# A graph layer's second attention and the keys behind it: output and x tiles moved into the first layer's score memory, first normed tiles and key biases loaded during the second layer

### What does this kernel compute?

```python
xn = _layernorm(x)
# graph part: 4 heads of 192, then 2 heads of 96
out1 = gat_conv(layer_norm(xn, norm_g, norm_b), src, dst, W1, a_src1, a_dst1, b1, H1, C1, N)
out2 = gat_conv(out1, src, dst, W2, a_src2, a_dst2, b2, H2, C2, N)
graph = concatenate([xn, out2], axis=-1) @ Wu + bu
# mixer part: linear attention on its own norm of xn
qkv = (layer_norm(xn, ln1_w, ln1_b) @ qkv_w + qkv_b)
k = elu(k) + 1.0
kv = einsum('bhsd,bhse->bhde', k, v)
# ... queries, projection, MLP
x = x + graph + mixer
x = x + experts(_layernorm(x))
```

### What was edited?

The second layer's outputs (`out2`, `o2h`, `o2l`) and the x tiles (`xw`, three instead of two) move from area RX, where X_hi and X_lo come next, to area RW, over the first layer's scores (`ssb`). SyncE issues the x tiles after the last slopes of layer one, and the first two normed tiles and the key biases after its last gather. A store to `xg_d` is waited for one tile later than before. The last steps of layer two are written out and mixed with the first two tiles of the keys: the last output's transposes go to another bank, the second tile's transposes and the last output product stand behind token tile 0, and the token tiles use the two PSUM slots in the other order. GpSimd waits for the stores at its tile 4, ahead of the key weights that take the place of the x tiles.

```diff
@@ areas
-                  + [("G2_", ...), ("ssb2_", ...), ("rr0_", ...), ("out2_0", [TP, H2 * C2], fp32),
-                     ("out2_1", [TP, H2 * C2], fp32), ("o2h", [C2, H2, TP + 1], f32r), ("o2l", [C2, H2, TP + 1], f32r),
-                     ("xw0", [TP, D], fp32), ("xw1", [TP, D], fp32)],
+                  + [("G2_", ...), ("ssb2_", ...), ("rr0_", ...)],
         RW = area(pages("wu", range(KT)),
                   [(f"sm{q}", [TP, N], fp32) for q in range(3)] + [("ssb", [TP, H1, N], fp32)],
+                  [(f"sm{q}_", [TP, N], fp32) for q in range(3)] + [("out2_0", [TP, H2 * C2], fp32), ("out2_1", [TP, H2 * C2], fp32),
+                   ("o2h", [C2, H2, TP + 1], f32r), ("o2l", [C2, H2, TP + 1], f32r), ("xw0", [TP, D], fp32), ("xw1", [TP, D], fp32),
+                   ("xw2", [TP, D], fp32)],
@@ PSUM
+        def out2_bank(t):
+            return (pb[0:C2, 2, :], pa[0:C2, 0, :])[t == NT - 1]
@@ SyncE
-            sp.wait_ge(*at("ssb2_ev", NT))
+            sp.wait_ge(*at("at_st", STEPS1))
             for s in range(2):
                 sp.wait_ge(*at(f"wt_out{s}", 16 * NT // 2))
-            for t in range(2):
-                sp.dma_start(RX[f"xw{t}"][:], wt_d[t]).then_inc(sem(f"xw_in{t}"), 16)
+            for t in range(3):
+                sp.dma_start(RW[f"xw{t}"][:], wt_d[t]).then_inc(sem(f"xw_in{t}"), 16)
+            sp.wait_ge(*at("at_o", STEPS1))
+            for t in range(2):
+                xs_load(t)
+            ... (the four loads of kvb, from below)
             for t in range(-3, NT):
                 if t + 5 < NT:
                     count_loads(NT + t + 5)
                 if t < 0:
                     continue
+                if t == NT - 1:
+                    xs_load(2)
                 sp.wait_ge(*at("xg_ev", t + 1))
-                sp.dma_start(xg_d[t], RX[f"xw{t % 2}"][:]).then_inc(sem(f"xg_out{t % 2}"), 16)
-                if t + 2 < NT:
-                    sp.wait_ge(*at(f"xg_out{t % 2}", 16 * (t // 2 + 1)))
-                    sp.dma_start(RX[f"xw{t % 2}"][:], wt_d[t + 2]).then_inc(sem(f"xw_in{t % 2}"), 16)
-            ... (the four loads of kvb)
-            for t in range(NT):
-                xs_load(t)
+                sp.dma_start(xg_d[t], RW[f"xw{t % 3}"][:]).then_inc(sem(f"xg_out{t % 3}"), 16)
+                if 1 <= t < NT - 2:
+                    sp.wait_ge(*at(f"xg_out{(t - 1) % 3}", 16 * ((t - 1) // 3 + 1)))
+                    sp.dma_start(RW[f"xw{(t - 1) % 3}"][:], wt_d[t + 2]).then_inc(sem(f"xw_in{(t - 1) % 3}"), 16)
+            for t in range(2, NT):
+                if t > 2:
+                    xs_load(t)
                 if 2 <= t < 2 + KT:
                     kv_load(1, t - 2)
@@ TensorE
-            for i in range(STEPS1, STEPS + 7):
+            for i in range(STEPS1, STEPS):
                 ...
-            pe.wait_ge(*at("at_n", STEPS))
+            gather(STEPS - 1)
             mix_back(0)
-            mix_back(1)
-            pe.wait_ge(*at("xg_ev", NT))
+            out2_back(NT - 2)
+            out2_wu(NT - 3)
+            out2_back(NT - 1)
+            out2_wu(NT - 2)
             for n in range(2 * NT):
                 g, t = divmod(n, NT)
                 if g == 0:
                     pe.wait_ge(*at("xm_lo", t + 1))
+                if n == 1:
+                    pe.wait_ge(*at("xg_ev", NT))
                 if n >= 2:
                     pe.wait_ge(*at("kv_ev", n - 1))
-                token_tile(wide(pb, n % 2), t, X, kvw[g], [kv_page(g, k) for k in range(KT)]).then_inc(sem("kv_mm"), 1)
+                token_tile(wide(pb, (n + 1) % 2), t, X, kvw[g], [kv_page(g, k) for k in range(KT)]).then_inc(sem("kv_mm"), 1)
+                if n == 0:
+                    mix_back(1)
+                    out2_wu(NT - 1)
                 if n:
                     kv_product(n - 1)
                 if n + 2 < NT:
                     mix_back(n + 2)
@@ GpSimd
                 if t == 2:
                     pool.wait_ge(*at("at_tr", 3 * STEPS))
+                if t == 4:
+                    pool.wait_ge(*at("wb_mm", NT))
+                    for s in range(3):
+                        pool.wait_ge(*at(f"xg_out{s}", 16 * len(range(s, NT, 3))))
@@ ScalarE, behind the steps of layer two
+            divided(STEPS - 2)
+            divided(STEPS - 1)
+            out2_high(NT - 2)
             x_out(0)
+            out2_high(NT - 1)
             x_out(1)
@@ VectorE, behind the steps of layer two
-            for s in range(2):
-                dve.wait_ge(*at(f"xg_out{s}", 16 * NT // 2))
+            denominator(STEPS - 2)
+            denominator(STEPS - 1)
+            out2_low(NT - 2)
+            graph_out(NT - 3)
+            split_tile(0, RT["ft0"][:], "xm_ev", "xm_lo")
+            graph_out(NT - 2)
+            out2_low(NT - 1)
+            split_tile(1, RT["ft1"][:], "xm_ev", "xm_lo")
+            graph_out(NT - 1)
             dve.wait_ge(*at("kvb_in", 64))
             dve.wait_ge(*at("vt_one", 1))
-            split_tile(0, RT["ft0"][:], "xm_ev", "xm_lo")
-            split_tile(1, RT["ft1"][:], "xm_ev", "xm_lo")
```

More of the change, by code:

```diff
@@ L265, in gps_layer @@
                   [(f"PT{q}_", [TP, N], fp32) for q in range(2)] + [(f"md{q}_", [TP, N], fp32) for q in range(2)]
-                  + [("G2_", [TP, NT, H2, C2 + 1], fp32), ("ssb2_", [TP, H2, N], fp32), ("rr0_", [TP, N], fp32), ("out2_0", [TP, H2 * C2], fp32),
-                     ("out2_1", [TP, H2 * C2], fp32), ("o2h", [C2, H2, TP + 1], f32r), ("o2l", [C2, H2, TP + 1], f32r),
-                     ("xw0", [TP, D], fp32), ("xw1", [TP, D], fp32)],
+                  + [("G2_", [TP, NT, H2, C2 + 1], fp32), ("ssb2_", [TP, H2, N], fp32), ("rr0_", [TP, N], fp32)],
                   [("X2", [TP, NT, D], fp32)])
@@ L478, in _, with xs_load @@
                     kv_load(0, L - 4)
-            sp.wait_ge(*at("ssb2_ev", NT))
+            sp.wait_ge(*at("at_st", STEPS1))
             for s in range(2):
                 sp.wait_ge(*at(f"wt_out{s}", 16 * NT // 2))
-            for t in range(2):
-                sp.dma_start(RX[f"xw{t}"][:], wt_d[t]).then_inc(sem(f"xw_in{t}"), 16)
+            for t in range(3):
+                sp.dma_start(RW[f"xw{t}"][:], wt_d[t]).then_inc(sem(f"xw_in{t}"), 16)
+            def xs_load(t):
+                if t >= 2:
+                    sp.wait_ge(*at("xm_tr", t - 1))
+                sp.dma_start(RT[f"xs{t % 2}"][:], xn_d[t]).then_inc(sem(f"xs_in{t % 2}"), 16)
+            sp.wait_ge(*at("at_o", STEPS1))
+            for t in range(2):
+                xs_load(t)
+            for g in range(2):
+                for v in range(2):
+                    o = (1 + v) * D + g * HD2
+                    sp.dma_start(RT[f"kvb{g}"][:, v, :], A["mix_qkv_b"][o:o + HD2].partition_broadcast(TP)).then_inc(sem("kvb_in"), 16)
             for t in range(-3, NT):
@@ L488, in _ @@
                     continue
+                if t == NT - 1:
+                    xs_load(2)
                 sp.wait_ge(*at("xg_ev", t + 1))
-                sp.dma_start(xg_d[t], RX[f"xw{t % 2}"][:]).then_inc(sem(f"xg_out{t % 2}"), 16)
-                if t + 2 < NT:
-                    sp.wait_ge(*at(f"xg_out{t % 2}", 16 * (t // 2 + 1)))
-                    sp.dma_start(RX[f"xw{t % 2}"][:], wt_d[t + 2]).then_inc(sem(f"xw_in{t % 2}"), 16)
[L496 to L499, removed]
-            def xs_load(t):
-                if t >= 2:
-                    sp.wait_ge(*at("xm_tr", t - 1))
-                sp.dma_start(RT[f"xs{t % 2}"][:], xn_d[t]).then_inc(sem(f"xs_in{t % 2}"), 16)
-            for t in range(NT):
-                xs_load(t)
+                sp.dma_start(xg_d[t], RW[f"xw{t % 3}"][:]).then_inc(sem(f"xg_out{t % 3}"), 16)
[5 more added lines that the diff above has]
+                    xs_load(t)
                 if 2 <= t < 2 + KT:
@@ L529, in _ @@
             sp.dma_start(RM["pb_row"][:], A["mix_proj_b"].partition_broadcast(TP)).then_inc(sem("pb_in"), 16)
-            for s in range(2):
-                sp.wait_ge(*at(f"xg_out{s}", 16 * NT // 2))
+            for s in range(3):
+                sp.wait_ge(*at(f"xg_out{s}", 16 * len(range(s, NT, 3))))
             for t in range(3):
@@ L777, in out2_back @@
                 for g in range(H2):
-                    last = nc.tensor.transpose(pb[0:C2, 2, g * P:g * P + TP], RX[f"out2_{t % 2}"][:, g * C2:(g + 1) * C2], ident[0:TP, 0:TP])
+                    last = nc.tensor.transpose(out2_bank(t)[:, g * P:g * P + TP], RW[f"out2_{t % 2}"][:, g * C2:(g + 1) * C2], ident[0:TP, 0:TP])
                 last.then_inc(sem("o2_tr"), 1)
@@ L787, in out2_wu @@
                 for g in range(H2):
-                    for n, (x_, w_) in enumerate(((RX["o2h"], wbp[g][0]), (RX["o2h"], wbp[g][1]), (RX["o2l"], wbp[g][0]))):
+                    for n, (x_, w_) in enumerate(((RW["o2h"], wbp[g][0]), (RW["o2h"], wbp[g][1]), (RW["o2l"], wbp[g][0]))):
                         for c in range(2):
@@ L806, in _ @@
             pe.wait_ge(*at("g2_one", 1))
```

(42 more changed lines are left out.)

### Where does the old version spend its time?

One profiled execution on the slowest core, in us unless ns is written; L12 is line 12 of the kernel. 1 busy time (PEld: TensorE's weight loads), 2 busy tenths in 40 slices (PEclk: granted clock), 3 DMA queues, 4 the chain that ended last, 5 costly groups with the idle time before them and its releaser, 6 DMA issues.

```text
span 2164.7 us, 28319 instructions
## 1 busy us (share of the span) xinstructions
PE 1954.3 (90%) x10975; PEld 1844.1 (85%) x10975; DVE 1176.7 (54%) x2061; ACT 594.0 (27%) x1176; POOL 556.3 (26%) x399
## 2 busy tenths in 40 slices
PE   6699878799978669999899999999997999999994
PEld 4367767799968569978799999999987999999994
DVE  7888324789867423266754433424466344274356
ACT  1342103688866322122330100100142011010021
POOL 3332420012000054050314412412205043043035
PEclk9789989899979779999999999999998999999997
DMA  3231210111112232000311101201023021021012
GB/s 123 97 111 66 88 53 2 55 52 45 43 51 94 90 105 71 23 23 26 115 55 59 59 17 42 59 9 51 15 70 104 8 59 52 16 73 42 18 47 111
DMA packets 74476, 124.32 MB, mean 57 GB/s; under 512 B 3297, under 2 KB 45065, under 8 KB 74348
## 3 DMA queue, kind: packets, MB, share of 16 engines
q1 hardware_dynamic: 74348, 122.59, 17.6%
HBM read 97.12 MB, written 25.45 MB: 57 GB/s over the span
## 4 chain that ended last, share of the span: by engine, by line
PE 76%; DVE 8%; DMA 6%; ACT 4%; issue 3%; POOL 1%; SPq 1%; DVEq 1%; ACTq 0%; POOLq 0%
PE pb L949 23%; PE pa L594 22%; PE pb L594 11%; PE pa L647 4%; PE pb L746 3%; PE pa L733 2%; PE pb L857 2%; PE pa L746 2%; DMA wt_d<-xu 1%; DMA md<-md_d 1%; DMA xg_d<-xw 1%; PE pb L764 1%; DMA xg<-xg_d 1%; ACT sm L1311 1%; DVE st L1844 1%
## 5 line engine op out<-in xcount | busy, mean ns | idle before, releaser
L949 PE MATMUL pb<-X_hi,uw_hi 128*128 128x416 f32 (+1 forms) x864 | 305.2, 353 | 6.4 <-issue 6.4
L949 PE MATMUL pb<-X_hi,uw_lo 128*128 128x416 f32 (+1 forms) x864 | 304.9, 353 | 0.0
L949 PE MATMUL pb<-X_lo,uw_hi 128*128 128x416 f32 (+1 forms) x864 | 304.6, 353 | 0.0
L1501 ACT ACTIVATE tr<-pb,V 128x418 f32<-128x418 f32 (+1 forms) x144 | 87.7, 610 | 768.1 <-PE pb L949 768.1
L594 PE MATMUL pa<-dw_hi,hh 128*125 128x384 f32 x960 | 246.4, 338 | 0.7 <-ACT tr L1501 0.7
L594 PE MATMUL pa<-dw_hi,hl 128*125 128x384 f32 x960 | 245.9, 337 | 0.0
L594 PE MATMUL pa<-dw_lo,hh 128*125 128x384 f32 x960 | 245.9, 337 | 0.0
L1898 DVE CAST hh<-tr 128x418 fp32r<-128x418 f32 (+1 forms) x144 | 115.2, 800 | 220.6 <-ACT tr L1501 220.6
L1067 POOL CAST uw_hi<-raw 128x768 fp32r<-128x768 f32 x48 | 42.9, 894 | 701.3 <-PE pb L949 609.6
L594 PEld LDWEIGHTS pa<-dw_hi,hh 128*125 128x125 f32 x960 | 172.4, 185 | 1.1 <-ACT tr L1501 1.0
L594 PEld LDWEIGHTS pa<-dw_hi,hl 128*125 128x125 f32 x960 | 172.9, 185 | 0.0
(11 more groups left out here) (349 smaller groups left out, 3746.3 us busy)
## 6 DMA issues: line engine op xcount, KB each, us to landing
raw<-in_L_mix_fc_w SPq DMA_DIRECT2D x48, 384.0 KB, 3.3
raw<-in_L_ffn_w SPq DMA_DIRECT2D x48, 384.0 KB, 3.3
md<-md_d SPq DMA_DIRECT2D x20, 610.4 KB
md_d<-mds SPq DMA_DIRECT2D x10, 610.4 KB
raw<-in_L_mix_qkv_w SPq DMA_DIRECT2D x24, 192.0 KB, 4.9
TOK<-in_x SPq DMA_DIRECT2D x10, 375.0 KB
xn_d<-TOK SPq DMA_DIRECT2D x10, 375.0 KB
xu<-in_x SPq DMA_DIRECT2D x10, 375.0 KB
```

The costliest lines, as they stand in the source:

```text
L949: last = nc.tensor.matmul(pb[:, j % 4, 0:n], w_[:, kk, :], x_[:, kk, o:o + n], start=(kk == 0 and q == 0), stop=(kk == KT - 1 and q == 2))
L1501: last = A_(RE[f"tr{j % 3}"][:, 0:w], pb[:, j % 4, 0:w], ACT.Identity if func == "mish" else func, bias=bias(b))
```

### How fast was the old version?

| what | value |
|---|---|
| time, median of 3 runs | 2163.68 us (2161.27 to 2164.46) |
| the profiled execution's own time | 2166.42 us |
| its span | 2164.7 us |
| TensorE busy | 1954.3 us, 90% |
| VectorE busy | 1176.7 us, 54% |
| ScalarE busy | 594.0 us, 27% |
| GpSimd busy | 556.3 us, 26% |
| moved over the span | 124.32 MB, mean 57 GB/s |
| TensorE on the chain that ended last | 76% of the span |

### What was expected?

TensorE was taken to bound the kernel nearly everywhere, but not at the seam where the change acts. Net 32 us there and 7 in the second layer: 2163.7 - 32 - 7 = 2124.7; predicted 2124 us, range 2111 to 2137.

### Faster or slower?

Change in run time: -1.6%.

The changed kernel takes 2130.61 us, median of 4 runs (2126.85 to 2132.93), against 2164.07 us (2161.27 to 2165.09) for the kernel before: ratio 0.9841, 95% interval 0.9826 to 0.9855. That is 33.5 us less; the interval reaches from 31.4 to 37.7 us.

The account below looks back on a forecast made before the run.

Parts of the forecast that it names:

- The hand-over from the graph's second layer to the keys: Between last gather and first token tile of the keys: tile starts about 7 us after the gather, removing 38 to 39.
- What is given back behind the first key tile: Behind token tile 0: second transposes and last output product cost about 3.6 us, late normed tiles 2 and 3 about 4.
- One us from the clock: At the first key tile: 7.8 us against 6.3 for the next, a low-clock cost that should mostly vanish, 1 us gained.
- The second layer: VectorE's mask waits, 18.1 us in four, behind SyncE's wait for store completion: the new order frees SyncE, 7 us counted.
- The ceiling: DMA engines' share of 0.28 and 0.29, at 99 GB/s, leaves little below the present 13.5 us for two steps.
- a path without a ceiling: Second layer's mask waits: if the DMA engines have no such ceiling, 15 us come back.
- The feared outcome: Early transfers queue ahead of second-layer masks and late normed tiles; each key tile waits some 4 us, end 2170; slower 0.03.

### Why was the prediction right, and where its terms missed?

The forecast was 2124 us, range 2111 to 2137; the kernel takes 2130.61 us against 2164.07. Direction and range held. The terms, against the traces of one execution each:

**The hand-over from the graph's second layer to the keys: right.** The forecast said that the first key tile would start about 7 us behind the last gather, because the biases and the first two normed tiles would be in place, and that 38 to 39 us would go. It starts 7.7 us behind it instead of 45.7: 38.0 us gone. This is the main cause of the measured gain, and it has two halves. With the early loads issued late again and all else changed, the kernel took 2146.4 us. With the early loads alone added to the kernel before, it took 2146.2 us, because VectorE then waited 7.5 us for the last x tile and 7.2 us for its store before it could write X_hi over it. Of the 38.0 us at this hand-over the two runs keep 19.5 and 17.4. So the early loads on one side, and the freed memory with the new order of work on the other, each leave about half of it on the table without the other. Which share is the memory's and which the order's is not shown: no run has only one of them.

**What is given back behind the first key tile: mis-sized.** The forecast had 3.6 us of moved work and about 4 us of late normed tiles, less 1 us from the clock, 6.6 in all. From the first key tile to the third it took 16.0 us before (778.5 to 794.6) and takes 27.2 now (728.6 to 755.7): 11.1 us. Of these the moved work is 2.9, the waits for the third and fourth normed tiles are 7.2 and 0.2, and some 0.8 is the clock. The third tile's load is issued at 730.0 and the tile is scaled at 742.6, since a store and an x load share the path with it. With that load asked for one turn earlier the kernel took 2131.3 us: the wait for the third tile fell to 2.8 us and one of 5.3 us for the fourth came up.

**One us from the clock: wrong.** The first key tile did get faster in the trace (7.81 to 6.31 us), but the new 7.2 us wait lies ahead of the second, whose matmuls then started at 1.2 GHz (0.84 us for two, 0.51 once at 2.4 GHz). The cost moved by one tile. Even the faster first tile can't be counted on. With the same order of work there, three other traces (SyncE waiting for its own store, rows in two parts, third tile asked for earlier) show 1.2 GHz at the output product ahead of that tile, and the tile ended 16.8 to 16.9 us behind the last gather instead of 14.0.

**The second layer: the cause right, the size low.** The forecast counted 7 of VectorE's 18.1 us of waits for masks, since the DMA engines seemed at a ceiling. The waits fell to 6.4 us, and the way from the first mask to the end of the last gather from 115.7 to 105.2 us, 10.5 less. With SyncE made to wait again for the store that it had just issued, the waits were back at 18.9 us and the kernel took 2144.3 us; so it was the wait in SyncE's program order. The ceiling is real, but it was read too low. The forecast took the 99 GB/s of a stretch in which store and mask went one after the other for the rate of a full path. Its own sum spoke against that: 1.36 MB at 99 GB/s take 13.7 us, more than the 13.5 that a tile took. The trace of before had slices well above and well below 99 (658 to 733 us):

```profile
GB/s 25 77 102 17 85 137 128 129 89 131 41 52 128 131 131 107 129 64 39 126 141 128 88 126 103 29 93 132 133 112 97 138 31 79 128 84 108 20 87 129
```

The new order fills the gaps and moved 109 and 107 GB/s in the two stretches from 657 to 721, with slices up to 141 again. The 7 was a guess between nothing and 15.

**The ceiling itself.** With the same bytes issued as rows 0 to 111 and rows 112 to 124, slices reached 313 GB/s, no mask was waited for, the layer took 13.8 us less than before the change, near the 15 that the forecast gave for a path without a ceiling, and the kernel took 2122.75 us. In whole tiles the DMA share was 0.31 and 0.30 of 16 engines in the two stretches from 657 to 721. The Trainium skill, in DMA: Bandwidth & Descriptors, section "Why a DMA increments its semaphore by 16 and not by 1", says that a transfer issued from SyncE is spread over the largest number of engines, up to 16, that divides the slowest dimension of both its sides. By that rule, as an estimate, 125 rows use 5 of 16, or 0.3125, and 112 rows all 16. This case agrees: the shares of 0.31 and 0.30, up to 9 tenths in slices with the rows split, and loads of 384.0 KB in 128 rows that landed in a median of 3.3 us.

**The sum.** 38.0 + 10.5 - 11.1 = 37.4 us, which is just what the changed stretch lost (312.0 to 274.6). The forecast had 38.5 + 7 - 6.6 = 39. Its closeness to the stretch is partly luck: the layer gave 3.5 us more than forecast, the work and waits behind the first key tile took 4.5 more. The medians show 33.5, with an interval of 31.4 to 37.7, so 5.5 less than forecast. A likely reason for the gap between 37.4 and 33.5 is that the traced execution, the fastest of its four, kept the high clock at the first key tile, worth 2.8 us, and had the highest mean clock (0.960; the others 0.957, 0.956 and 0.953). This is not shown, as the others were not traced.

**The feared outcome.** The strongest way to the other side was that every key tile would wait some 4 us for its input. Two waited, 7.2 and 0.2 us; from the third on the tiles follow one another every 7.6 us, as before.

### What carries over to other kernels?

At a seam between two stages look for what the next stage needs that depends on nothing of the last one, and ask both what issues its loads late and what memory its first output lies on: here early loads alone, and everything else without them, each gave about half. Where one engine issues all transfers, let it wait for a store only when the buffer is wanted, not right behind the issue. Size what is given back from how long a load takes next to the ones that will be under way with it, not from its time alone; and check whether the row count of a tile lets its transfers use all DMA engines.

### What did the runs show of the hardware that was not expected?

Transfers of 125 rows stay at about a third of the DMA path. In the changed kernel no slice of the second layer passed 143 GB/s with them, and 313 GB/s were reached with the same bytes cut at row 112. A load moved ahead in a full path only moved the wait: with the third normed tile asked for earlier, the waits for the third and fourth were 8.1 us together instead of 7.4.

The clock at one and the same place was not the same in all runs. With TensorE busy for 13.86 and 13.76 of 15 us, then 3.25 of 5.20 and 3.30 of 5.10, it stayed at 2.4 GHz in one trace and fell to 1.2 GHz in the other, which made the first key tile end 2.8 us later. A difference of 3 us between the traces of two kernels should be looked up in the clock before it is put down to the change.
